# Turning, negating and sending the score maxima in two halves of two batches

## The chip, the cores and the metric

One core of a Trainium2 chip runs the kernel. The metric is the device time of one execution in microseconds. Of the kernel before, 3 runs give a median of 767.83 us (767.32 to 768.02).

## What is computed

A batch of 32 images and texts goes through one transformer block. Per batch element there are 25 image tokens (a 16x16 patch convolution of the first 80x80 pixels, plus position embeddings) and 128 text tokens (a quantised embedding table), 153 tokens of width 192. What matters here is the attention and the mixture of experts behind it:

```python
x = layernorm(h)
q, k, v = split_heads(x @ Wq.T + bq), split_heads(x @ Wk.T + bk), split_heads(x @ Wv.T + bv)   # 12 heads of 16
scores = q @ k.T / sqrt(16) + chebyshev_bias(alphas)          # per batch and head, 153 x 153
h = h + softmax(scores, axis=-1) @ v
y = layernorm(h)
h = h + expert_shared(y) + sum_over_3_experts(weight * expert(y))   # silu(y @ gate) * (y @ up) @ down, top 2 of 3
```

The softmax subtracts each row's maximum. The kernel computes that maximum itself, from scores that it makes a first time for nothing else.

## The kernel before, in words

**Groups.** The 32 batch elements are worked in 8 groups of 4 (`NB` = 4, `g` from 0 to 7). In a group the stages follow one another, and the down projections of group `g - 1` (20 units of three matmuls each, six passes in the trace, `down(n, u)`) are spread among the stages of group `g` to fill TensorE.

**Operands of the scores.** `q_stack` and `k_stack` hold for each head and each token a column of 128 rows: 96 rows of three-way bf16 splits of q and k, 30 rows for the bias and, in rows 126 and 127 of `q_stack` (`MAX0` = 126), the high and low part of minus the row maximum, against ones in `k_stack`. So a product over all 128 rows gives scores with the maximum already taken off.

**By-query stage.** For each group, 12 steps `s` (batch `s // 3`, four heads `s % 3`) compute scores over rows 0 to 125 only, queries on partitions: `txt_by_query(g, s)` (L1068, matmuls L1056) for the text queries into PSUM banks 0/1 and 2/3 in turn, and `img_by_query(g, b)` (matmuls L1064) for the image queries of a batch into banks 4 and 5, two batches at once, at steps 2 and 7 (`IMG_ROWS_AT`, L228). VectorE reduces them to maxima in `mx` (`maxima_txt`, L744; `maxima_img`, L751). Step `s` of the matmuls waits for the maxima of step `s - 2`, whose banks it takes. After the matmuls of steps 0 to 8, TensorE does one down unit of group `g - 1` (`down`, L1191), which VectorE adds up in `combine` (L841, L846) ahead of the maxima of the next step; VectorE also has the router's small operations (`gates`, L795 to L821) between steps 0 and 4. At step 10 TensorE computes the values of the image tokens (`values_all`), which waits for the tenth `combine`.

**The maxima's way to the stacks.** After step 11 and the values of batches 0 and 1, TensorE waits for all maxima and turns `mx` into bank 5 (L1238: 60 columns of maxima become 60 rows). ScalarE writes the negated high part to `neg_max` (`neg_high`, L571), VectorE the low part (`neg_low`, L756). SyncE's queue (`load_neg_max`, L343) then issues three stores of `neg_max` to a scratch array in HBM (L348, L351 twice), waits for them, and issues four loads, one for each batch, into rows 126 and 127 of `q_stack` (L356). Meanwhile TensorE does `pick_img_values` (L1047), the values of batches 2 and 3 and four more down units (three of them in a row at the end).

**By-key stage.** Again 12 steps: scores over all 128 rows with keys on partitions (`txt_by_key`, L1099; `img_by_key`, L1064), exponentials on ScalarE (`exps_a` L535, `exps_b` L541), and the products with the values (L1113, L1120). The first step of batch `b` waits for that batch's load (`nm_in[b].wait`). The gate and up projections (L998), the largest stage, follow.

**Order of the work.** Each engine's order is written out by hand: an engine goes through its own list, and a wait holds up all that stands behind it in that list. In group 0 there are no down units of an earlier group. There ScalarE also converts four late weight pieces (`high_weights(4)` to `(7)`, L576) between the values and the first exponential, and SyncE waits in `store_images` for two stores of image rows before it comes to `load_neg_max(0)`.

## Time and profile before

| | |
|---|---|
| median of 3 runs | 767.83 us |
| the profiled execution | 770.18 us |
| its span, first to last instruction | 768.4 us |
| TensorE busy, mean granted clock | 735.7 us (96%), 0.978 |
| VectorE busy | 494.8 us (64%) |
| ScalarE busy | 313.5 us (41%) |
| GpSimd busy | 129.7 us (17%) |
| DMA, mean | 56 GB/s |

PE is TensorE's matmuls and PEld its weight loads, DVE is VectorE, ACT ScalarE, POOL GpSimd, SP SyncE, SPq its queue of DMA issues. Matmuls overlap in the records, so a row's duration is longer than the time it keeps the engine; the distance from one start to the next tells that. The granted clock is 1.00 at the full 2.4 GHz and 0.50 at 1.2 GHz.

### The profile page before, as it was taken

The numbers are of one execution on the slowest core, as the hardware profiler recorded it, in microseconds if no ns is written. First come the engines' busy times: TensorE is split into PE (matmuls) and PEld (weight loads), VectorE is DVE, ScalarE is ACT, GpSimd is POOL, SyncE is SP. The second block draws the span as 40 slices with busy tenths as digits, with TensorE's granted clock in tenths as the row PEclk, the third lists the DMA queues.
The fourth block names the chain that finished last, engine by engine and source line by source line (L and its number), as shares of the span: only waits on it lengthen the run. The fifth ranks groups of instructions, "written<-read, shape, count | busy, mean of one in ns | idle before, by whom it ended". The sixth has DMA issues, their size and how long they took to land.

```text
span 768.4 us, 17106 instructions
## 1 busy us (share of the span) xinstructions
PE 735.7 (96%) x6548; PEld 654.1 (85%) x6548; DVE 494.8 (64%) x1503; ACT 313.5 (41%) x722; POOL 129.7 (17%) x178
## 2 busy tenths in 40 slices
PE   3888999999999999999999999999999999999988
PEld 1675799979998799978998799978999699987987
DVE  6555864878476863869457773868548783758433
ACT  2415562164523563154522554145621645235320
POOL 2234220310212120311203111201203102101000
PEclk8687999999999999999999999999999999999999
DMA  7780022100401013000311004000221004000000
GB/s 233 208 283 9 2 69 87 26 11 21 140 20 25 25 55 101 24 8 26 107 48 30 23 7 153 22 9 26 82 74 26 14 14 151 4 5 27 1 1 24
DMA packets 37932, 42.68 MB, mean 56 GB/s; under 512 B 9287, under 2 KB 34967, under 8 KB 37661
## 3 DMA queue, kind: packets, MB, share of 16 engines
q1 hardware_dynamic: 35403, 37.46, 16.0%
q0 software_dynamic: 1536, 3.15, 1.5%
q8 instruction: 52, 0.85, 0.4%
q10 hardware_dynamic: 912, 0.98, 0.4%
q14 instruction: 29, 0.24, 0.1%
HBM read 13.25 MB, written 4.73 MB: 23 GB/s over the span
## 4 chain that ended last, share of the span: by engine, by line
PE 75%; DVE 17%; issue 3%; DMA 2%; POOL 1%; ACT 1%; SPq 0%; ACTq 0%; DVEq 0%; POOLq 0%
PE ps L998 42%; PE ps L1191 12%; DVE mx L744 6%; PE ps L1099 4%; PE ps L1113 3%; PE ps L1120 3%; DVE mx L751 2%; PE ps L1015 2%; PE ps L1064 2%; PE ps L1008 2%; DVE h L846 2%; PE ps L1130 1%; DVE h L841 1%; PE ps L1056 1%; PE ps L1016 1%
## 5 line engine op out<-in xcount | busy, mean ns | idle before, releaser
L998 PE MATMUL ps<-x2t,w_hi 128*128 128x356 f32 (+1 forms) x1152 | 280.5, 309 | 0.0
L998 PE MATMUL ps<-x2t,w_lo 128*128 128x256 f32 (+1 forms) x768 | 223.9, 303 | 0.0
L998 PEld LDWEIGHTS ps<-x2t,w_hi 128*128 128x128 f32 x1152 | 197.3, 188 | 0.2
L1191 PE MATMUL ps<-w_down,hid 128*128 128x192 f32 (+1 forms) x960 | 183.1, 334 | 1.9 <-DVE h L841 1.9
L830 DVE TENSOR_TENSOR hid<-sg,ps 128x256 f32<-128x256 f32 (+1 forms) x192 | 90.8, 473 | 131.4 <-PE ps L998 110.0
L1191 PEld LDWEIGHTS ps<-w_down,hid 128*128 128x128 f32 (+1 forms) x960 | 154.1, 187 | 5.7 <-DVE h L841 2.2
L998 PEld LDWEIGHTS ps<-x2t,w_lo 128*128 128x128 f32 x768 | 144.3, 188 | 0.0
L566 ACT ACTIVATE sg<-ps 128x256 f32<-128x256 f32 (+1 forms) x192 | 81.3, 424 | 123.7 <-PE ps L998 119.2
L744 DVE TENSOR_REDUCE mx<-ps 128x4 f32<-128x612 f32 x96 | 73.8, 787 | 9.1 <-PE ps L1056 9.0
L846 DVE SCALAR_TENSOR_TENSOR h<-ps,rt,h 128x192 f32<-128x192 f32 (+1 forms) x120 | 49.8, 415 | 33.4 <-PE ps L1191 31.7
L535 ACT ACTIVATE hid<-ps 128x459 f32<-128x459 f32 x96 | 53.2, 554 | 31.8 <-PE ps L1099 22.5
L434 POOL DMA_INDIRECT tok<-in_table,token_ids x32 | 31.2, 975 | 187.4 <-issue 177.2
L541 ACT ACTIVATE hid<-ps 128x306 f32<-128x306 f32 x96 | 40.9, 427 | 43.3 <-PE ps L1064 40.0
L457 POOL TENSOR_TENSOR qk_parts<-qk_rest,qk_parts 128x306 bf16<-128x306 f32 x48 | 35.1, 755 | 103.2 <-ACT qk_parts L528 103.2
L448 POOL TENSOR_TENSOR var_eps<-mv,eps 128x1 f32<-128x1 f32 (+2 forms) x40 | 7.8, 196 | 245.5 <-DVE mv L700 245.5
L1113 PE MATMUL ps<-hid,v_img 128*128 128x153 f32 x192 | 46.4, 324 | 2.4 <-DVE ctxi L763 2.3
L1099 PE MATMUL ps<-q_stack,k_stack 128*128 128x153 bf16 x384 | 43.2, 237 | 3.9 <-DMA q_stack<-neg_max_scratch 3.9
L1056 PE MATMUL ps<-k_stack,q_stack 126*128 126x153 bf16 x384 | 42.7, 236 | 4.2 <-DVE mx L744 3.2
L1099 PEld LDWEIGHTS ps<-q_stack,k_stack 128*128 128x128 bf16 x384 | 24.8, 99 | 25.2 <-issue 18.1
L1120 PE MATMUL ps<-hid,v_txt 128*32 128x153 f32 x768 | 42.7, 298 | 0.0
L1056 PEld LDWEIGHTS ps<-k_stack,q_stack 126*128 126x128 bf16 x384 | 30.5, 99 | 12.8 <-DVE mx L744 8.0
L998 PE MATMUL ps<-x1t,w_hi 128*128 128x306 f32 x144 | 37.4, 325 | 1.0 <-DVE x1t L719 1.0
(130 smaller groups left out, 978.4 us busy)
## 6 DMA issues: line engine op xcount, KB each, us to landing
q_stack<-qk_parts SPq DMA_DIRECT2D x48, 160.0 KB, 2.7
k_stack<-qk_parts SPq DMA_DIRECT2D x45, 160.0 KB, 2.8
q_stack<-qk_parts SPq DMA_DIRECT2D x48, 80.0 KB, 2.1
hid<-in_w_split SPq DMA_DIRECT2D x8, 458.0 KB, 4.7
k_stack<-qk_parts SPq DMA_DIRECT2D x42, 80.0 KB, 2.0
out<-h SPq DMA_DIRECT2D x8, 384.0 KB
hid<-in_patches SPq DMA_DIRECT2D x4, 300.0 KB, 9.5
w_down<-in_w_down SPq DMA_DIRECT2D x1, 1152.0 KB, 8.2
```

Source lines behind the costliest of these rows:

```text
L535: nc.scalar.activation(prob[s % 2][:, 0:3 * S], ps[:, 3 * (s % 2), 0:3 * S], ACT.Exp, scale=0.25).then_inc(exp_a.handle, 1)
L541: nc.scalar.activation(prob[s % 2][:, 3 * S:5 * S], ps[:, 3 * (s % 2) + 1, 0:2 * S], ACT.Exp, scale=0.25).then_inc(exp_b.handle, 1)
L566: nc.scalar.activation(sg[:, j % 2, 0:n], ps[:, GU_BANKS[j % 3][0], 0:n], ACT.Silu).then_inc(silu_done.handle, 1)
L744: v.tensor_reduce(mx[:, c:c + 4].rearrange("p (k h) -> p k h", k=2), ps[:, bank:bank + 2, 0:2 * S].rearrange("p k (h c) -> p k h c", h=2), ...
L830: v.tensor_tensor(hid[:, ec, SHARE[hf]], sg[:, j % 2, 0:n], ps[:, GU_BANKS[j % 3][1], 0:n], ALU.mult).then_inc(hid_done.handle, 1)
L846: v.scalar_tensor_tensor(h2[r, t], ps[r, bank, 0:D], rt[r, 7, t, e - 1:e], h2[r, t], ALU.mult, ALU.add).then_inc(comb_done.handle, 1)
L998: ins = mm(out, l, r, start=(i == 0), stop=(i == 4))
L1056: ins = mm(ps[:, bank + i // 2, S * (i % 2):S * (i % 2 + 1)], left[rows, 4 * t + i, c:c + TXT], right[rows, 4 * t + i, c:c + S], start=Tru ...
L1099: ins = mm(ps[:, bank + i // 3, at:at + S], k_stack[:, 4 * t + i, c:c + TXT], q_stack[:, 4 * t + i, c:c + S], start=True, stop=True)
L1113: mm(ps[:, PV_BANK[s % 2], 0:S], v_img[:, s // QUADS, s % QUADS], prob[s % 2][:, 4 * S:5 * S], start=True, stop=False)
L1120: ins = mm(ps[32 * i:32 * i + 32, PV_BANK[s % 2], 0:S], v_txt[:, b, 4 * t + i], prob[s % 2][:, S * i:S * (i + 1)], start=False, stop=True)
L1191: ins = mm(ps[0:n_tok(t), bank, 0:D], hid[:, CH * e + c, tok_cols(t)], w_down[:, CH * e + c], start=(c == 0), stop=(c == CH - 1))
```

## The change

Maxima of batches 0 and 1 and of batches 2 and 3 get a plane of `mx` each (30 columns used in each). The first plane is turned by TensorE right after the text matmuls of step 6, into bank 4, and the second where the whole was turned before, into bank 5. Each half has its own `neg_high`, `neg_low`, three stores and two loads. ScalarE's first `neg_high` stands ahead of `img_values`; its second waits for the stores of the first half, since both write `neg_max`. VectorE's first `neg_low` follows the maxima of step 6. The image matmuls of batches 2 and 3 move from step 7 to step 8, and wait for the first half's bank to be read. SyncE's queue does the whole first half, then the whole second.

```diff
--- before.py
+++ after.py
@@ -116,9 +116,12 @@
         v_txt = sb("v_txt", [P, NB, HEADS, 32])
         v_img = sb("v_img", [P, NB, QUADS, P])
         pick = sb("pick", [P, NB, 32])
-        mx = sb("mx", [P, P])
-        NM = NB * HEADS + NB * QUADS
+        HB = NB // 2
+        NMT, NM = HB * HEADS, HB * (HEADS + QUADS)
+        mx = sb("mx", [P, 2, P])
         neg_max = sb("neg_max", [NM, 2, P], BF16)
+        TURN_BANK = [4, 5]
+        HALF0_AT = 6
 
 
         hid = sb("hid", [P, EC, TOK])
@@ -167,14 +170,14 @@
         xn1_done, x1t_done, x1_high, x1_split = count("xn1_done", T), count("x1t_done", T), count("x1_high", T), count("x1_split", T)
         xn2_done, x2t_done, x2_high, x2_split = count("xn2_done", T), count("x2t_done", T), count("x2_high", T), count("x2_split", T)
         qk_done, qk_high, qk_sub, qk_mid, qk_low = (count(n, 2 * QKC) for n in ("qk_done", "qk_high", "qk_sub", "qk_mid", "qk_low"))
-        nm_stored = count("nm_stored", 16 * 3)
+        nm_stored = count("nm_stored", 2 * 16 * 3)
         stacks_in = count("stacks_in", 16 * 24)
         v_mm, v_all_done, v_txt_done = count("v_mm", NB + 1), count("v_all_done", 1), count("v_txt_done", NB)
         x1i_done = count("x1i_done", 1)
         v_img_mm, v_img_done = count("v_img_mm", 1), count("v_img_done", 4)
         s1_txt, max_txt = count("s1_txt", NB * QUADS), count("max_txt", NB * QUADS)
         s1_img, max_img = count("s1_img", NB), count("max_img", NB)
-        mt_done, nm_high, nm_done = count("mt_done", 1), count("nm_high", 1), count("nm_done", 1)
+        mt_done, nm_high, nm_done = count("mt_done", 2), count("nm_high", 2), count("nm_done", 2)
         nm_in = [count(f"nm_in{b}", 16) for b in range(NB)]
         s2_a, s2_b, exp_a, exp_b, pv_done, pv_copied = (
             count(n, NB * QUADS) for n in ("s2_a", "s2_b", "exp_a", "exp_b", "pv_done", "pv_copied"))
@@ -225,7 +228,7 @@
 
         FIRST = 2 * T
         WITH_VALUES = FIRST + 4
-        IMG_ROWS_AT = {2: (0, 1), 7: (2, 3)}
+        IMG_ROWS_AT = {2: (0, 1), 8: (2, 3)}
         SLOT = [1, 3, 5, 10]
 
         def unit(u, tail=False):
@@ -340,19 +343,19 @@
                 for share, products in ((0, range(6)), (1, range(6)), (3, range(3))):
                     exchange_share(sp, 0, share, products)
 
-            def load_neg_max(n):
-
-                nm_high.wait(sp, n)
-                nm_done.wait(sp, n)
-                nb = NB * HEADS
-                sp.dma_start(nm_d[:, :, :, 0:TXT].rearrange("i b h c -> (b h) i c"), neg_max[0:nb]
+            def load_neg_max(n, half):
+
+                nm_high.wait(sp, n, half + 1)
+                nm_done.wait(sp, n, half + 1)
+                batches = slice(HB * half, HB * half + HB)
+                sp.dma_start(nm_d[:, batches, :, 0:TXT].rearrange("i b h c -> (b h) i c"), neg_max[0:NMT]
                              ).then_inc(nm_stored.handle, 16)
                 for i in range(2):
-                    sp.dma_start(nm_d[i, :, :, TXT:S].rearrange("b (t q) c -> (b t) q c", q=4),
-                                 neg_max[nb:NM, i].rearrange("t (q s) -> t q s", q=4)[:, :, 0:IMG]
+                    sp.dma_start(nm_d[i, batches, :, TXT:S].rearrange("b (t q) c -> (b t) q c", q=4),
+                                 neg_max[NMT:NM, i].rearrange("t (q s) -> t q s", q=4)[:, :, 0:IMG]
                                  ).then_inc(nm_stored.handle, 16)
-                nm_stored.wait(sp, n)
-                for b in range(NB):
+                nm_stored.wait(sp, n, 16 * 3 * (half + 1))
+                for b in range(HB * half, HB * half + HB):
                     sp.dma_start(q_stack[MAX0:P, :, PAD * b:PAD * b + S], nm_d[:, b]).then_inc(nm_in[b].handle, 16)
 
             def store_out(n):
@@ -399,7 +402,8 @@
 
             def group(g, first=False, left=2):
 
-                load_neg_max(g)
+                load_neg_max(g, 0)
+                load_neg_max(g, 1)
                 if left > 1:
                     load_ids(g + 2)
                     load_image(g + 2)
@@ -566,9 +570,11 @@
                 nc.scalar.activation(sg[:, j % 2, 0:n], ps[:, GU_BANKS[j % 3][0], 0:n], ACT.Silu
                                      ).then_inc(silu_done.handle, 1)
 
-            def neg_high(g):
-                mt_done.wait(act, g)
-                nc.scalar.activation(neg_max[:, 0], ps[0:NM, 5, 0:P], ACT.Copy, scale=-1.0
+            def neg_high(g, half):
+                mt_done.wait(act, g, half + 1)
+                if half:
+                    nm_stored.wait(act, g, 16 * 3)
+                nc.scalar.activation(neg_max[:, 0], ps[0:NM, TURN_BANK[half], 0:P], ACT.Copy, scale=-1.0
                                      ).then_inc(nm_high.handle, 1)
 
             def high_weights(i):
@@ -609,6 +615,7 @@
                 if first:
                     for n in range(1, G):
                         keep_image(n)
+                neg_high(g, 0)
                 img_values(g)
                 if first:
                     act.wait_ge(w_split, 2)
@@ -617,7 +624,7 @@
                     nc.scalar.activation(w_route[:, :, 4:8], w_lo[:, :, C_R:C_R + 4].bitcast(F32), ACT.Copy
                                          ).then_inc(route_low, 1)
                 values(g, [0, 1])
-                neg_high(g)
+                neg_high(g, 1)
                 values(g, [2, 3])
                 if first:
                     for i in range(4, 8):
@@ -740,20 +747,20 @@
             def maxima_txt(g, s):
                 b, t, bank = s // QUADS, s % QUADS, 2 * (s % 2)
                 s1_txt.wait(dve, g, s + 1)
-                c = HEADS * b + 4 * t
-                v.tensor_reduce(mx[:, c:c + 4].rearrange("p (k h) -> p k h", k=2),
+                c = HEADS * (b % HB) + 4 * t
+                v.tensor_reduce(mx[:, b // HB, c:c + 4].rearrange("p (k h) -> p k h", k=2),
                                 ps[:, bank:bank + 2, 0:2 * S].rearrange("p k (h c) -> p k h c", h=2), AX, ALU.max
                                 ).then_inc(max_txt.handle, 1)
 
             def maxima_img(g, b):
                 s1_img.wait(dve, g, b + 1)
-                c = NB * HEADS + QUADS * b
-                v.tensor_reduce(mx[:, c:c + QUADS], ps[:, 4 + b % 2, 0:QUADS * S].rearrange("p (t c) -> p t c", t=QUADS),
+                c = NMT + QUADS * (b % HB)
+                v.tensor_reduce(mx[:, b // HB, c:c + QUADS], ps[:, 4 + b % 2, 0:QUADS * S].rearrange("p (t c) -> p t c", t=QUADS),
                                 AX, ALU.max).then_inc(max_img.handle, 1)
 
-            def neg_low(g):
-                nm_high.wait(dve, g)
-                v.scalar_tensor_tensor(neg_max[:, 1], ps[0:NM, 5, 0:P], -1.0, neg_max[:, 0],
+            def neg_low(g, half):
+                nm_high.wait(dve, g, half + 1)
+                v.scalar_tensor_tensor(neg_max[:, 1], ps[0:NM, TURN_BANK[half], 0:P], -1.0, neg_max[:, 0],
                                        ALU.mult, ALU.subtract).then_inc(nm_done.handle, 1)
 
             def copy_ctx(g, s):
@@ -914,12 +921,14 @@
                     if not first and 0 < s < FIRST:
                         combine(g - 1, s)
                     maxima_txt(g, s)
+                    if s == HALF0_AT:
+                        neg_low(g, 0)
                     for b in IMG_ROWS_AT.get(s, ()):
                         maxima_img(g, b)
                     if not first:
                         for _, k in among_maxima(s):
                             gates(g - 1, k)
-                neg_low(g)
+                neg_low(g, 1)
                 values(g)
                 for i in range(4):
                     if left and i == 2:
@@ -1073,7 +1082,15 @@
                 scores_txt(q_stack, k_stack, slice(0, MAX0), s // QUADS, s % QUADS, 2 * (s % 2)
                            ).then_inc(s1_txt.handle, 1)
 
+            def turn_maxima(g, half):
+                max_txt.wait(pe, g, NB * QUADS // 2 * (half + 1))
+                max_img.wait(pe, g, HB * (half + 1))
+                nc.tensor.transpose(ps[:, TURN_BANK[half], 0:P], mx[:, half], ident[:]).then_inc(mt_done.handle, 1)
+
             def img_by_query(g, b):
+                if b == 2:
+                    nm_high.wait(pe, g, 1)
+                    nm_done.wait(pe, g, 1)
                 if g == 0 and b < 2:
                     img_copied.wait(pe, [6, 7][b] - 1)
                 if b >= 2:
@@ -1220,6 +1237,8 @@
                 stacks_in.wait(pe, g)
                 for s in range(NB * QUADS):
                     txt_by_query(g, s)
+                    if s == HALF0_AT:
+                        turn_maxima(g, 0)
                     for b in IMG_ROWS_AT.get(s, ()):
                         img_by_query(g, b)
                     if not first and s < FIRST - 1:
@@ -1233,9 +1252,7 @@
                 values(g, 0)
                 max_img.wait(pe, g, 3)
                 values(g, 1)
-                max_txt.wait(pe, g)
-                max_img.wait(pe, g)
-                nc.tensor.transpose(ps[:, 5, 0:P], mx[:], ident[:]).then_inc(mt_done.handle, 1)
+                turn_maxima(g, 1)
                 if first:
                     pe.wait_ge(late_loaded, 16 * 3)
                 pick_img_values(g)
```

## Rows read from the trace of the kernel before

**Rows 1.** The page's chain that ended last: share of the span by line.
```profile
PE ps L998 42%; PE ps L1191 12%; DVE mx L744 6%; PE ps L1099 4%; PE ps L1113 3%; PE ps L1120 3%; DVE mx L751 2%; PE ps L1015 2%; PE ps L1064 2%; PE ps L1008 2%; DVE h L846 2%; PE ps L1130 1%; DVE h L841 1%; PE ps L1056 1%; PE ps L1016 1%
```
**Rows 2.** Waits of TensorE: us in total, times, longest us.
```profile
PE ps L1099 <- DMA q_stack<-neg_max_scratch: 3.9, 2, 3.7
```
**Rows 3.** Timeline, group 0: start, us, engine, line, form, count, [idle before <-releaser].
```profile
63.11 3.52 ACT L576 ACTIVATE w_hi<-hid 128x916 fp32r<-128x916 f32 x4
...
66.50 0.67 PE L1099 MATMUL ps<-q_stack,k_stack 128*128 128x153 bf16 x4 [3.66 <-DMA q_stack<-neg_max_scratch]
...
67.17 0.55 ACT L535 ACTIVATE hid<-ps 128x459 f32<-128x459 f32 x1 [0.54 <-PE ps L1099]
```
**Rows 4.** Timeline, last downs and first by-key matmuls: group 4, then group 7.
```profile
414.77 3.11 PE L1191 MATMUL ps<-w_down,hid 128*128 128x192 f32 x18
...
418.15 0.43 PE L1099 MATMUL ps<-q_stack,k_stack 128*128 128x153 bf16 x4 [0.27 <-DMA q_stack<-neg_max_scratch]
...
679.75 3.11 PE L1191 MATMUL ps<-w_down,hid 128*128 128x192 f32 x18
...
682.70 0.43 PE L1099 MATMUL ps<-q_stack,k_stack 128*128 128x153 bf16 x4
```
**Rows 5.** Timeline, group 7, by-query steps 6 to 8, around the new turn.
```profile
668.78 0.43 PE L1056 MATMUL ps<-k_stack,q_stack 126*128 126x153 bf16 x4
668.82 0.78 DVE L744 TENSOR_REDUCE mx<-ps 128x4 f32<-128x612 f32 x1
...
669.04 1.19 PE L1191 MATMUL ps<-w_down,hid 128*128 128x192 f32 x6
...
669.85 0.79 DVE L744 TENSOR_REDUCE mx<-ps 128x4 f32<-128x612 f32 x1
...
670.07 0.43 PE L1056 MATMUL ps<-k_stack,q_stack 126*128 126x153 bf16 x4
...
670.55 0.41 DVE L846 SCALAR_TENSOR_TENSOR h<-ps,rt,h 128x192 f32<-128x192 f32 x1
...
670.94 1.24 PE L1191 MATMUL ps<-w_down,hid 128*128 128x192 f32 x6
...
671.58 1.17 DVE L751 TENSOR_REDUCE mx<-ps 128x3 f32<-128x459 f32 x2
...
672.66 0.41 DVE L846 SCALAR_TENSOR_TENSOR h<-ps,rt,h 128x192 f32<-128x192 f32 x1
```
**Rows 6.** Timeline, group 7, by-query steps 9 to 11.
```profile
673.82 0.25 PEld L1056 LDWEIGHTS ps<-k_stack,q_stack 126*128 126x128 bf16 x4 [0.30 <-DVE mx L744]
...
674.01 2.19 DVE L744 TENSOR_REDUCE mx<-ps 128x4 f32<-128x612 f32 x3
...
674.85 0.25 PEld L1056 LDWEIGHTS ps<-k_stack,q_stack 126*128 126x128 bf16 x4 [0.18 <-DVE mx L744]
```
**Rows 7.** Timeline, group 7: the turn, what follows it, and the two negations.
```profile
676.27 0.32 PE L1238 MATMUL ps<-ident,mx 128*128 128x128 f32 x1
...
676.52 1.13 PE L1047 MATMUL ps<-ctx_n,pick 100*32 100x48 f32 x32
...
676.70 0.26 ACT L571 ACTIVATE neg_max<-ps 60x128 bf16<-60x128 f32 x1
676.99 0.28 DVE L756 SCALAR_TENSOR_TENSOR neg_max<-ps,neg_max 60x128 bf16<-60x128 f32 x1 [0.79 <-ACT neg_max L571]
```
**Rows 8.** Chain of waits, group 0, by time: start, us, what.
```profile
61.67 0.92 SPq L351
62.63 1.94 DMA neg_max_scratch<-neg_max
64.59 1.78 DMA q_stack<-neg_max_scratch
```
**Rows 9.** Windows of group 0's by-key: PE, PEld, DVE, ACT, POOL busy, clock, DMA share.
```profile
66.50:73.50 7.00, 6.96 (x62) 4.07 (x62) 3.74 (x8) 3.69 (x9) 6.01 (x3) 0.51 0.07 15
74.00:81.00 7.00, 7.00 (x100) 4.52 (x99) 5.62 (x28) 5.49 (x12) 2.16 (x4) 1.00 0.00 0
```

## The prediction

> **What bounds the kernel now.** I read the chain that ended last first. TensorE's gate and up projections carry 42% of the span and the down projections 12%, but VectorE's maxima have 6% and 2% of their own [rows 1]: by-query is the place where two engines limit each other, and where this change puts its new work. Then TensorE's waits, to see what the maxima's trip costs: it waited for the loads of the maxima only twice in eight groups, 3.9 us in all, 3.7 of it once [rows 2]. The timeline shows the long wait in group 0, which has no down units to fill the time [rows 3]. The other is in group 4: from the start of the last three down units to by-key it takes 418.15 - 414.77 = 3.38 us, against 682.70 - 679.75 = 2.95 us in group 7, so 0.43 us are lost there, and none in the other six [rows 4]. So what the change can hide is 4.1 us at most, nearly all of it once.
>
> **What goes: the wait ahead of by-key.** In group 0 TensorE was free 3.66 us before 66.50, at 62.84. What is late next is ScalarE: its four weight conversions run from 63.11 to 66.63 and stand ahead of the first exponential, which came at 67.17 [rows 3]. TensorE can compute the first scores earlier, but the products with the values need the exponentials. These can move from 67.17 to about 66.66: a gain of 0.5 us, not 3.66. In group 4 the whole 0.43 us goes, since down units and not ScalarE stand ahead. Sum: -0.9 us. The second half's loads are first needed at step 6 of by-key, and the trip from the first long store issue to the landing takes 64.59 + 1.78 - 61.67 = 4.7 us [rows 8]. A by-key step has 18 matmul records and 100 of them pass in 7.0 us at full clock [rows 9], so six steps take 7.6 us, with downs on top: the trip stays hidden.
>
> SyncE's queue gets more to do. The two legs took 1.94 and 1.78 us for little data [rows 8], and now there are two such trips, three more stores per group, and the same four loads. The first trip lies beside by-query, the second beside the downs. What is queued behind them (next ids, image, output, exchange) is awaited only in later stages, so I take 0; without that cover it would be up to one trip, 4.7 us, in a group. ScalarE's second negation must not overwrite `neg_max` before the first stores are done; these are issued from about 670.9 and take 62.63 + 1.94 - 61.67 = 2.9 us and the issue of the first on top, so they are done before its place at 676.70 [rows 7, 8]. The Trainium skill (DMA: Bandwidth & Descriptors, Anatomy of one DMA) puts a fixed cost of about 2.0 us on each DMA whatever its size and advises elsewhere on the page to issue early and wait late; by that rule alone the change would pay the whole exposed wait, which is the second rival's case below. Its size agrees with the legs here.
>
> **What comes: a stop of TensorE in the middle of by-query.** This is in the seven groups that have down units; I work it out in group 7 [rows 5]. The text matmuls of step 6 start at 668.78 and the next down unit at 669.04. Now the turn stands between them, and it needs the maxima of step 5, the one before. Those start at 668.82 and end at 669.60. Before, only step 7's matmuls asked for them, at 670.07, one down unit later. TensorE restarts 0.04 us after maxima end (674.01 for step 9's start plus the 0.79 of one reduction gives 674.80, and the weights load at 674.85 [rows 5, 6]), so the turn starts near 669.66. It keeps TensorE 676.52 - 676.27 = 0.25 us [rows 7]. The down unit starts near 669.91 instead of 669.04: **+0.87 us**.
>
> ScalarE is idle then. Its negation follows the turn and takes 0.26 us, ending near 670.35; VectorE's takes 0.28 us [rows 7] and follows the maxima of step 6, which end at 670.64. So it doesn't wait, if ScalarE is prompt, and it lies in the time in which VectorE waits for the later down unit: I cost it at 0. Without that cover it is 0.28 us per group.
>
> Then it is carried on. The down unit takes 1.19 us, to 671.10, and VectorE's combine, which followed the maxima closely at 670.55, starts at 671.13: +0.58. The image matmuls are gone from step 7, so the next down unit starts 1.03 + 0.26 = 1.29 us after the last, at 671.20, and ends near 672.38, while VectorE is ready for its combine at 671.13 + (671.58 - 670.55) = 672.16: another 0.25 us. From there VectorE has the same work in another order, back to back: maxima of step 8, two image maxima, combine, maxima of step 9. Before, this stretch from 670.55 to 674.01 took 3.46 us; now step 9's maxima start at 671.13 + 3.46 + 0.25 = 674.84: **+0.83**. TensorE's last text matmuls wait for those maxima, before and after ([rows 6]: the last row), and behind them it works without a gap through values, turn and downs to by-key. So the 0.83 us reach the group's end. What is recovered is already in it: TensorE waited 0.30 and 0.18 us in steps 10 and 11 [rows 6], and the first of these falls away because the image maxima no longer come just ahead of step 8.
>
> Bounds for this term: if VectorE took nothing of it and only TensorE's queue counted, 0.87 - 0.48 = 0.39 us; if VectorE's negation also waited for ScalarE and was not covered, 0.83 + 0.28 = 1.11 us. I take 0.83, where each wait is read from rows. Times 7: **+5.8 us** (2.7 to 7.8).
>
> **Group 0** has no downs, and VectorE bounds by-query there. The turn asks for maxima that the next step's matmuls ask for anyway, so it adds its 0.25 us beside VectorE and perhaps 0.28 us of negation, and the moved image step fills a hole. ScalarE's second negation waits for the first half's stores, which stand on SyncE behind the image stores, and it holds up value copies; these have until 63.11, when the weight conversions start. I take 0, with -0.3 and +1.0 as ends.
>
> **Sum** against the profiled execution, 770.18 us (span 768.4): -0.9 + 5.8 + 0 = +4.9, so 775.1. The median of the runs is 767.83, 2.35 lower; from it the forecast is **772.7 us**, slower by 0.64%. Runs of this kernel can tell about 0.2% (1.5 us) from no change.
>
> **The rivals.** (a) The stop is mostly absorbed: TensorE loses 0.87 and gets back both waits of steps 10 and 11, so +2.7 - 0.9 = +1.8, 769.6 us. For it: those waits exist. Against: VectorE has no slack left from step 7 on. Chance 0.12.
>
> (b) Faster: the first by-key wait was the limit, and the turn finds its maxima ready. The place is the turn of step 6; it decides if step 5's maxima end before 669.04, where they end at 669.60 in the row. Then the downs don't move, and the -3.66 - 0.43 stay: 763.7 us. Both must hold, and both rows speak against. Chance 0.05.
>
> (c) The clock. In group 0 TensorE stood still 3.66 us ahead of by-key and then ran at a granted clock of 0.51 from 66.5 to 73.5, 1.2 GHz in nearly all of it; later it had 1.00 [rows 3, 9]. With scores computed early this idle time is cut in two. If the clock held 2.4 GHz, those 62 records would take about 7.0 x 62 / 100 = 4.3 us instead of 7.0: -2.7 us, 770.0. Against: some 3 us of waiting for ScalarE are left. The Trainium skill (TensorE: Matmul & The Clock Gate, What's actually happening) says that activity releases the throttle, which is the default; the fall after the idle stretch agrees, and no run here shows on which side this case falls. Chance 0.12.
>
> (d) More waits than I see: VectorE's negation on ScalarE, or ScalarE's on the stores in group 0. With +0.28 per group, +2.0: 774.7 us. Chance 0.11.
>
> (e) The new order is neutral, because the down unit and VectorE swap slack: within 0.2%, 767.8 us. Chance 0.03. The forecast has 0.57.
>
> **The numbers.** The likeliest case gives 772.7 us. The range from 769.8 to 775.0 takes in (c), (d) and the wider part of the forecast; left out are (b), (e) and most of (a). Over 769.4 us lie the forecast, (c), (d) and over half of (a): slower 0.86. Within 0.2% lie (e) and the rest of (a): 0.08. Faster 0.06: (b), and a little for what I overlook.
>
> **What would show it.** Right: the turn in the middle starts some 0.05 us after the end of step 5's maxima, with TensorE idle about half a microsecond before it in each of seven groups; the distance from one group's by-key to the next's grows from about 88.2 us ((682.70 - 418.15) / 3 [rows 4]) to about 89.0; no wait for the loads of the maxima at by-key; the first exponential of group 0 right behind the weight conversions. Wrong: the middle turn follows its matmuls without a gap, the groups keep 88.2 us, or VectorE waits for ScalarE at its first negation.

## The result

The changed kernel takes 771.65 us (median of 5 runs, 771.06 to 771.91) against 767.83 us of the kernel before (5 runs, 766.25 to 769.24): 3.8 us slower, ratio 1.005, 95% interval 1.0036 to 1.0064. Its profiled execution took 771.29 us with a span of 769.5 us. The profiled execution of before, 770.18 us, lay 2.35 us over its median, so the two spans are only 1.1 us apart, and the traces have to be compared stage by stage.

The forecast was 772.7 us with a range of 769.8 to 775.0.

### The profile page after: what moved, and what is told of

Read it like the earlier page. It is cut to its first block, busy times and chain, and to the rows that moved or that the text cites. A ratio compares the mean times of both kernels' runs of the same rounds, so it can differ in the third digit from the quotient of the medians.

```text
span 769.5 us, 17194 instructions
## 1 busy us (share of the span) xinstructions
PE 733.0 (95%) x6556; PEld 650.9 (85%) x6556; DVE 499.9 (65%) x1511; ACT 316.0 (41%) x730; POOL 130.3 (17%) x178
## 4 chain that ended last, share of the span: by engine, by line
PE 74%; DVE 17%; issue 3%; DMA 3%; ACT 1%; POOL 1%; SPq 0%; ACTq 0%; DVEq 0%; POOLq 0%
PE ps L1007 41%; PE ps L1208 13%; DVE mx L751 4%; PE ps L1116 3%; PE ps L1130 3%; PE ps L1137 2%; DVE mx L758 2%; PE ps L1024 2%; PE ps L1017 2%; PE ps L1073 2%; DVE h L853 1%; PE ps L1147 1%; DVE h L848 1%; DMA img_scratch<-xn 1%; PE ps L1056 1%
## 5 line engine op out<-in xcount | busy, mean ns | idle before, releaser
L1208 PE MATMUL ps<-w_down,hid 128*128 128x192 f32 (+1 forms) x960 | 181.1, 331 | 1.9 <-DVE h L848 1.9
L1116 PE MATMUL ps<-q_stack,k_stack 128*128 128x153 bf16 x384 | 42.9, 235 | 2.4 <-DMA q_stack<-neg_max_scratch 2.4
L1116 PEld LDWEIGHTS ps<-q_stack,k_stack 128*128 128x128 bf16 x384 | 24.7, 98 | 23.3 <-issue 13.7
L1065 PE MATMUL ps<-k_stack,q_stack 126*128 126x153 bf16 x384 | 40.8, 233 | 2.8 <-DVE mx L751 2.5
L1130 PEld LDWEIGHTS ps<-hid,v_img 128*128 128x128 f32 x192 | 30.4, 193 | 10.0 <-ACT hid L545 5.5
```

The source lines that it names most:

```text
L1065: ins = mm(ps[:, bank + i // 2, S * (i % 2):S * (i % 2 + 1)], left[rows, 4 * t + i, c:c + TXT], right[rows, 4 * t + i, c:c + S], start=Tru ...
L1116: ins = mm(ps[:, bank + i // 3, at:at + S], k_stack[:, 4 * t + i, c:c + TXT], q_stack[:, 4 * t + i, c:c + S], start=True, stop=True)
L1130: mm(ps[:, PV_BANK[s % 2], 0:S], v_img[:, s // QUADS, s % QUADS], prob[s % 2][:, 4 * S:5 * S], start=True, stop=False)
L1208: ins = mm(ps[0:n_tok(t), bank, 0:D], hid[:, CH * e + c, tok_cols(t)], w_down[:, CH * e + c], start=(c == 0), stop=(c == CH - 1))
```

## The profile after

First TensorE's waits in the changed kernel (us in total, times, longest), which answer [rows 2]:

```profile
PE ps L1088 <- DVE mx L751: 3.4, 8, 0.5
...
PE ps L1116 <- DMA q_stack<-neg_max_scratch: 2.4, 1, 2.4
...
PE ps L1130 <- ACT hid L545: 1.5, 1, 1.5
```

L1088 is the turn. TensorE waits for the maxima ahead of it 8 times, nearly half a microsecond each: the middle turn. By-key (L1116) has one wait left, in group 0; what held it is looked at below. The last row is TensorE's wait for the first exponentials of group 0. The wait of group 4 is gone, as its last downs and first by-key matmuls show against [rows 4] (timeline):

```profile
415.78 3.11 PE L1208 MATMUL ps<-w_down,hid 128*128 128x192 f32 x18
418.73 0.43 PE L1116 MATMUL ps<-q_stack,k_stack 128*128 128x153 bf16 x4
```

2.95 us from one to the other, where it was 3.38.

In the other traces of kernels that send the whole in groups 1 to 7, by-key comes between 0 and 0.7 us late in all, so the 0.43 is one draw of several.

Now the stop itself, group 7 of the changed kernel, by-query steps 6 to 11 (timeline: start, us, engine, line, form, count, [idle before <-releaser]); it answers [rows 5, 6]:

```profile
670.84 0.43 PE L1065 MATMUL ps<-k_stack,q_stack 126*128 126x153 bf16 x4
670.88 0.78 DVE L751 TENSOR_REDUCE mx<-ps 128x4 f32<-128x612 f32 x1
...
671.72 0.33 PE L1088 MATMUL ps<-ident,mx 128*128 128x128 f32 x1 [0.45 <-DVE mx L751]
...
671.88 1.14 PE L1208 MATMUL ps<-w_down,hid 128*128 128x192 f32 x6
671.91 0.78 DVE L751 TENSOR_REDUCE mx<-ps 128x4 f32<-128x612 f32 x1
672.08 0.27 ACT L577 ACTIVATE neg_max<-ps 30x128 bf16<-30x128 f32 x1 [1.64 <-PE ps L1088]
672.61 0.27 DVE L763 SCALAR_TENSOR_TENSOR neg_max<-ps,neg_max 30x128 bf16<-30x128 f32 x1
...
673.06 0.42 DVE L853 SCALAR_TENSOR_TENSOR h<-ps,rt,h 128x192 f32<-128x192 f32 x1 [0.18 <-PE ps L1208]
...
674.35 0.42 DVE L853 SCALAR_TENSOR_TENSOR h<-ps,rt,h 128x192 f32<-128x192 f32 x1 [0.17 <-PE ps L1208]
...
676.80 2.19 DVE L751 TENSOR_REDUCE mx<-ps 128x4 f32<-128x612 f32 x3
...
677.64 0.25 PEld L1065 LDWEIGHTS ps<-k_stack,q_stack 126*128 126x128 bf16 x4 [0.19 <-DVE mx L751]
```

The maxima of step 5 end at 671.66 and the turn starts 0.06 us later, after 0.45 us of idle TensorE. VectorE's negation at 672.61 follows its maxima without a wait and lies in time in which VectorE would have waited: even so 0.18 us are left until its combine at 673.06. Then it waits once more, 0.17 us. The turn keeps TensorE only 0.16 us ahead of the down unit (671.88 - 671.72), and the down unit starts 1.04 us behind its text matmuls instead of 0.26. From step 6's text matmuls to step 11's it is 677.64 - 670.84 = 6.80 us, where it was 674.85 - 668.78 = 6.07: +0.73 us.

The stretch from a group's first by-query matmul to its first by-key matmul, read in the timelines, says it for all groups; groups 1 to 7 agree within 0.01 us once the wait for the loads in single groups (0.1 to 0.5 us, group 4 mostly) is left out:

| kernel | groups 1 to 7, us | more than before |
|---|---|---|
| before | 22.29 | |
| the change | 23.02 | 0.73 |
| wait alone (e1) | 22.77 | 0.48 |
| turn alone (e2) | 22.29 | 0.00 |
| images at step 8 alone (e3) | 22.28 | 0.00 |
| turn behind the down unit (e5) | 22.61 | 0.32 |
| turn and negation at step 7 (e6) | 22.48 | 0.19 |

One more stretch differs, and it doesn't belong to the stages that were changed. From the last by-key's start to the end of the span the kernel before takes 85.7 us and the changed one 84.0. Both start the last down units after 1.9 us of idle TensorE; before, the granted clock then was 0.50 (1.2 GHz) for a while, and in the change it stayed at 1.00. Windows of the same stage, before and then after (stretch; busy us and count of PE, PEld, DVE, ACT and POOL; granted clock, DMA share, GB/s):

```profile
745.80:749.10 3.30, 3.30 (x12) 3.27 (x11) 0.40 (x2) 0.00 (x0) 0.00 (x0) 0.50 0.02 5
748.60:751.90 3.30, 3.30 (x22) 3.30 (x21) 1.07 (x3) 0.00 (x0) 0.00 (x0) 1.00 0.00 0
```

The traces of e0 to e4, e8 and e10 have the 85.7 us, those of e5, e6, e7 and e9 the 84.0. So all four kernels with halves in every group lack the slow stretch, but so does e7, which has the whole in groups 1 to 7. Whether these 1.7 us belong to the change stays open.

## The experiments: steady groups

**e0, the kernel before again.** No edit.

> The kernel before, unchanged, for a second trace. Its profiled execution was 2.35 us over its median, and the one of after 0.4 us under its own, so the two traces may not differ by the change alone in group 0. Theory: the steady groups repeat to 0.05 us (88.18 us from one by-key to the next), and group 0 differs from execution to execution by 1 to 2 us with the stretches in which the granted clock is 0.50. Rival: group 0 repeats too, and the 2.35 us lie elsewhere. Time: the same, ratio 1.000.

768.25 us, ratio 1.0006 (0.9992 to 1.0019). The steady groups repeat (22.29 us, 0.52 us more in group 4 and 0.17 in group 5). Group 0, from its first by-query matmul to group 1's, takes 82.40 us here and took 83.61 in the first trace. So the theory holds in its sizes, and group 0 must be read over several traces. The clock goes along with it: over the 14 us from the first by-query matmul it was 0.76 in the first trace and 0.88 in e0. Between all sessions single runs of the kernel before lay from 765.4 to 771.5 us.

**e1, the wait alone.**

```diff
                 for s in range(NB * QUADS):
                     txt_by_query(g, s)
+                    if not first and s == 6:
+                        max_txt.wait(pe, g, 6)
```

> The kernel before, and in groups 1 to 7 TensorE waits for the maxima of step 5 ahead of the down unit of step 6, with no turn there. Theory A (the stop is the cost): the down unit starts 0.6 us late, VectorE's combine behind it 0.33 us late, and the group ends 0.33 us later: 7 x 0.33 = +2.3 us, 770.1. Theory B (the added instructions are the cost, and the wait is filled by slack): 0, 767.8.

771.91 us, ratio 1.0044 (1.0026 to 1.0063): a wait without any added work costs as much in time, within the measurement, as the whole change. Per group it is 0.48 of the 0.73 us. Group 7 of e1, timeline:

```profile
670.65 0.43 PE L1056 MATMUL ps<-k_stack,q_stack 126*128 126x153 bf16 x4
670.69 0.79 DVE L744 TENSOR_REDUCE mx<-ps 128x4 f32<-128x612 f32 x1
...
671.53 1.24 PE L1191 MATMUL ps<-w_down,hid 128*128 128x192 f32 x6 [0.45 <-DVE mx L744]
671.72 0.79 DVE L744 TENSOR_REDUCE mx<-ps 128x4 f32<-128x612 f32 x1
...
672.82 0.42 DVE L846 SCALAR_TENSOR_TENSOR h<-ps,rt,h 128x192 f32<-128x192 f32 x1 [0.31 <-PE ps L1191]
```

The down unit starts 0.88 us behind its text matmuls, where 0.26 was the rule [rows 5]: +0.62. VectorE's combine comes 1.10 us after the start of the maxima ahead of it, where 0.70 was the rule: +0.40, and the group loses 0.48. Theory B is out. The size was 0.33 in the expectation, too small: the restarted down unit takes 1.24 us instead of 1.19, and the combine of the 100-row down unit comes 0.07 us later behind its maxima too (0.77 us after their start instead of 0.70).

**e2, the turn alone**, of a constant, so that it waits for nothing of step 5.

```diff
+                    if not first and s == 6:
+                        max_img.wait(pe, g, 2)
+                        nc.tensor.transpose(ps[:, 4, 0:P], ident[:], ident[:])
```

> The kernel before, and in groups 1 to 7 TensorE turns the constant identity into bank 4 ahead of the down unit of step 6; it needs no maxima of step 5, and nothing reads it. Theory A: the down unit starts 0.25 us late, which ends before VectorE is free for its combine at 670.55 (669.04 + 1.19 + 0.25 = 670.48), so 0 to +0.1 us per group, 767.8 to 768.5. Theory B: the slot is paid in full in each group, 7 x 0.25 = +1.75, 769.6.

Steady groups 22.29 us: the slot alone costs nothing, it ends before VectorE is free. The down unit starts only 0.39 us behind its text matmuls here (timeline, group 7), 0.13 later than before and not 0.25:

```profile
668.34 0.43 PE L1056 MATMUL ps<-k_stack,q_stack 126*128 126x153 bf16 x4
...
668.73 1.14 PE L1191 MATMUL ps<-w_down,hid 128*128 128x192 f32 x6
```

The time, 769.33 us, ratio 1.0017 (0.9999 to 1.0035), can't tell 0 from 1.75 us and its median lies nearer the rival's; the trace decides it.

Together with e1, 0.73 - 0.48 = 0.25 us of the change's loss are left, and e1 differs from the change by three things: the turn, the negation, and the images at step 8. The rows suggest how they combine. With the images gone from step 7, VectorE waits for TensorE at both combines of the change (0.18 and 0.17 us) where e1 has one such wait (0.31), so TensorE's 0.16 us for the turn are no longer covered. No run has the wait with just one of the three, so this split is not shown.

**e3, the images at step 8 alone.**

```diff
-        IMG_ROWS_AT = {2: (0, 1), 7: (2, 3)}
+        IMG_ROWS_AT = {2: (0, 1), 8: (2, 3)}
```

> The kernel before with the image matmuls and maxima of batches 2 and 3 at step 8 instead of 7, one part of the change alone. Theory A: VectorE has the same work in another order, so 0 per steady group; TensorE's wait of 0.30 us in step 10 goes, the one of step 11 stays; group 0 gains up to 0.3. 767.5 to 768.0. Theory C (the new order is the cost): most of the 0.73 us per group, +3 to +5 us.

767.24 us, ratio 0.9991 (0.9977 to 1.0005), steady groups 22.28: the new order costs nothing.

**e5, the turn behind the down unit.**

```diff
                     txt_by_query(g, s)
-                    if s == HALF0_AT:
-                        turn_maxima(g, 0)
...
                         down(g - 1, s + 1)
+                    if s == HALF0_AT:
+                        turn_maxima(g, 0)
```

> The change with the middle turn behind the down unit of step 6 instead of ahead of it. TensorE then finds the maxima of step 5 ready. Theory A with VectorE's chain as the bound: no stop, but the negation now follows a later turn, so VectorE waits for ScalarE about 0.1 us ahead of its 0.28 and its next combine is 0.4 to 0.5 us late: +3 us over the groups, less 1.5 in group 0 and 0.4 in group 4, 769.0. Theory D (only TensorE's stop counts): 0 per steady group, 766.0. Rival B (the doubled instructions cost wherever they stand): 0.73 per group, 771.5.

769.38 us, ratio 1.0026 (1.0013 to 1.004). Group 7, timeline:

```profile
670.29 0.78 DVE L751 TENSOR_REDUCE mx<-ps 128x4 f32<-128x612 f32 x1
670.50 0.27 PE L1088 MATMUL ps<-ident,mx 128*128 128x128 f32 x1
...
670.82 0.27 ACT L577 ACTIVATE neg_max<-ps 30x128 bf16<-30x128 f32 x1 [2.00 <-PE ps L1088]
...
671.11 0.28 DVE L763 SCALAR_TENSOR_TENSOR neg_max<-ps,neg_max 30x128 bf16<-30x128 f32 x1
671.32 0.40 DVE L853 SCALAR_TENSOR_TENSOR h<-ps,rt,h 128x192 f32<-128x192 f32 x1
```

No stop on TensorE, but VectorE's negation waits for ScalarE's and then has no cover: its combine comes 671.32 - 670.29 = 1.03 us after the maxima's start instead of 0.70, 0.33 more, and 0.32 more in the group. The expectation had 0.4 to 0.5. Theory D, that only TensorE's stop counts, is out.

**e6, turn and negation one step later.**

```diff
-        HALF0_AT = 6
+        HALF0_AT = 7
```

> The change with the middle turn, and VectorE's first negation, at step 7 instead of 6. The text matmuls of step 7 have already waited for the maxima that the turn needs, and ScalarE's negation is done before VectorE comes to its own behind the maxima of step 7. Theory A with VectorE's chain as the bound: 0.20 to 0.28 us per group for the negation alone, +1.4 to +2.0, less 1.9 for groups 0 and 4: 767.4 to 768.0. Theory D: 0 per steady group, 766.0. Rival B: 771.5.

768.02 us, ratio 0.9999 (0.9984 to 1.0014). Timeline, group 7:

```profile
669.30 0.28 PE L1088 MATMUL ps<-ident,mx 128*128 128x128 f32 x1
...
669.85 0.78 DVE L751 TENSOR_REDUCE mx<-ps 128x4 f32<-128x612 f32 x1
...
670.55 0.27 DVE L763 SCALAR_TENSOR_TENSOR neg_max<-ps,neg_max 30x128 bf16<-30x128 f32 x1
670.75 0.40 DVE L853 SCALAR_TENSOR_TENSOR h<-ps,rt,h 128x192 f32<-128x192 f32 x1
```

VectorE waits for nothing here; what is left is the negation itself on VectorE's path, 670.75 - 670.55 = 0.20 us, and 0.19 in the group. So one constant moved by one takes away three quarters of the loss per group. The other quarter, 7 x 0.19 = 1.3 us, is about what groups 0 and 4 give back in the traces, and the time is that of the kernel before.

## The experiments: group 0

Three distances in group 0, from the timelines: from the first by-query matmul to ScalarE's first weight conversion, from there to the first exponential, from there to group 1's first by-query matmul.

| kernel | to conversions | to exponential | to group 1 | sum |
|---|---|---|---|---|
| before | 15.84 | 4.06 | 63.71 | 83.61 |
| e0 | 14.41 | 3.80 | 64.19 | 82.40 |
| e1 | 16.24 | 4.20 | 63.90 | 84.34 |
| e2 | 16.26 | 3.68 | 64.16 | 84.10 |
| e3 | 14.86 | 3.93 | 63.62 | 82.41 |
| the change | 15.15 | 3.43 | 63.58 | 82.16 |
| e4 | 14.62 | 3.43 | 63.67 | 81.72 |
| e5 | 14.88 | 3.42 | 63.94 | 82.24 |
| e6 | 15.46 | 3.42 | 63.45 | 82.33 |
| e9 | 14.51 | 3.43 | 63.64 | 81.58 |

The first five send the maxima whole, the last five in halves. The means are 83.37 and 82.01 us: 1.36 us less. Of that 0.51 is in the second column, and that is clear: the four conversions take 3.52 us, and with halves the exponential follows directly, every time, where it came 0.25 to 0.77 us later without them. The other 0.60 and 0.26 lie within the spread of either kind.

The 0.60 goes along with TensorE's clock. Over the 14 us from the first by-query matmul the granted clock was 0.76 in four of the five with the whole (before, e1, e2, e3: 15.80 us to the conversions in the mean) and 0.88 in e0 (14.41) and in all five with halves (14.92). At the same clock the halves are no shorter, against one trace. So nothing here shows that by-query of group 0 gains by the change.

**e4, the change in group 0 only**; groups 1 to 7 as before. The main lines of the edit:

```diff
-                load_neg_max(g, 0)
-                load_neg_max(g, 1)
+                if first:
+                    load_neg_max(g, 0)
+                    load_neg_max(g, 1)
+                else:
+                    load_whole(g)
...
-                    if s == HALF0_AT:
+                    if first and s == HALF0_AT:
                         turn_maxima(g, 0)
```

> The change in group 0 only; groups 1 to 7 turn, negate and send the whole as before, with the images at step 7. Theory A (the stop costs 0.73 us in each of groups 1 to 7 and nothing else does; group 0 gains): 88.17 us from by-key to by-key, group 0 shorter by 1.0 to 1.5 us, so 766.4 to 766.9 against 767.9. Rival: group 0's gain is its clock's chance and not the change's, 767.9.

767.68 us, ratio 0.9996 (0.9981 to 1.0011). The steady groups are back at 22.29 us, which settles where the loss was. Group 0 is shorter in the trace, but the time doesn't show it: the median lies at the rival's 767.9 and not at 766.4 to 766.9, while the interval reaches to -1.5 us, so a gain of 1.0 to 1.5 us is neither shown nor excluded.

**e7, e4 with two of the four conversions moved behind the exponentials of steps 1 and 2; e8, that move alone in the kernel before.**

```diff
-                    for i in range(4, 8):
+                    for i in range(4, 6):
                         high_weights(i)
...
                         exps_b(g, s)
+                    if first and s in (1, 2):
+                        high_weights(5 + s)
```

> The change in group 0 only, and ScalarE's conversions of weight pieces 6 and 7 moved behind the exponentials of steps 1 and 2. Theory A (with the maxima there early, ScalarE's four conversions are what is late next): two conversions of 0.88 us leave the path, so the first exponential of group 0 comes 1.3 to 1.8 us earlier than in the variant without the move (18.05 us after the first by-query matmul there), directly behind the second conversion; 765.9 to 766.5 if it lasts. Rival E (something else, the image loads or a product, is late next as well): less than 0.5 us earlier.

> The kernel before with the same move of two conversions alone. Theory A: the loads of the maxima hold the first scores until 3.7 us after the values, so the first exponential doesn't come earlier than about 0.4 us: 767.5 to 767.9, and TensorE's wait for the loads in group 0 stays 3 us or more. Rival F (only the conversions were ever late): 1.3 to 1.8 us earlier, 766.3.

e8: 767.84 us, ratio 1.0001 (0.9987 to 1.0015). Its conversions and first exponential, in the timeline:

```profile
60.43 1.81 ACT L576 ACTIVATE w_hi<-hid 128x916 fp32r<-128x916 f32 x2
64.63 0.55 ACT L535 ACTIVATE hid<-ps 128x459 f32<-128x459 f32 x1 [2.38 <-PE ps L1101]
```

ScalarE is now idle for 2.38 us, since the loads hold the first scores: in the kernel before two waits stand side by side, and taking one away gives nothing. With the loads early, in e7, the same move gives 766.32 us, ratio 0.9979 (0.9967 to 0.9991). But the first exponential came 17.47 us after the first by-query matmul, 0.58 earlier than in e4 and neither 1.3 to 1.8 nor under 0.5: the time fell where theory A had it, the mechanism is half of rival E's. The timeline of e7 names what was late next:

```profile
62.29 0.27 ACT L601 ACTIVATE neg_max<-ps 30x128 bf16<-30x128 f32 x1 [2.81 <-DMA neg_max_scratch<-neg_max]
```

ScalarE's second negation waited 2.81 us for the first half's stores. The changed kernel has the same wait. Its chain of waits through group 0 (start, us, what):

```profile
47.96 9.89 DMA img_scratch<-xn
57.85 0.02 issue
57.86 0.30 SPq L351
...
58.21 0.92 SPq L354
59.13 0.04 issue
59.17 1.82 DMA neg_max_scratch<-neg_max
...
61.07 0.27 ACT neg_max L577
61.34 0.42 ACT v_txt L605 x2
61.76 1.93 ACT w_hi L582 x3
```

The half that was ready near 53.4 is first issued at 57.86, since SyncE stands in `store_images` until the image rows have landed, 9.89 us after their issue; its stores are done at 61.0, and only then may the second half overwrite `neg_max`. VectorE's copies of the image values stand behind that wait too; they end at 63.08, and by-key starts at 63.26. The waits above put its 2.4 us down to the loads, which were issued at 61.00: both came within 0.2 us of each other, and in e5 and e6 by-key starts 0.06 us behind the last copy. So loads and copies hold by-key side by side, and both stand behind `store_images`.

**e9, the change without that wait**: the second half's columns of `mx` are moved by 32, so that it is turned and negated into rows 32 to 61.

```diff
-                if half:
-                    nm_stored.wait(act, g, 16 * 3)
-                nc.scalar.activation(neg_max[:, 0], ps[0:NM, TURN_BANK[half], 0:P], ACT.Copy, scale=-1.0
+                nc.scalar.activation(neg_max[32 * half:32 * half + NM, 0], ps[32 * half:32 * half + NM, TURN_BANK[half], 0:P], ACT.Copy, scale=-1.0
...
-                c = HEADS * (b % HB) + 4 * t
+                c = 32 * (b // HB) + HEADS * (b % HB) + 4 * t
```

> The change, with the second half negated into rows 32 to 61 of its buffer, so that ScalarE no longer waits for the first half's stores. Theory G (in group 0 that wait, 2.3 us in the changed kernel's trace, is the next one on the way: the stores stand behind the image stores on SyncE's queue, and behind the wait stand VectorE's value copies, on which by-key waits): the wait is gone, the weight conversions start right behind the value copies, 0.7 us or more earlier against the first by-query matmul (15.15 us after it in the changed kernel, near 14.4 here), and the time is 0.5 to 1.2 us below the change's: 770.5 to 771.1. Rival: the conversions start no earlier, 771.6. Groups 1 to 7 keep 88.9 us in either.

The wait is gone and the conversions start 14.51 us after the first by-query matmul, 0.64 earlier than in the change. That alone doesn't carry theory G: e4, which has the wait (0.86 us in its trace), has 14.62. The time is 771.65 us, ratio 1.0043 (1.0027 to 1.0059), the same as the change's and above the 770.5 to 771.1 expected. A gain of half a microsecond can't be told in it, so the rival stands.

**e10, e7 with rows of its own for the second half.** The edits of e7 and e9 together.

> The change in group 0 only, two weight conversions moved behind the first exponentials, and the second half negated into rows of its own. Theory G: in the variant without own rows ScalarE waited 2.8 us for the stores and TensorE 2.7 us ahead of by-key, so 0.5 to 2 us of them go; 764.5 to 766.0 against 767.7 before. Rival: the first half's loads, behind the same image stores, hold by-key anyway, so nothing is gained over 766.3.

765.48 us against 768.29 in the same session, ratio 0.9962 (0.9948 to 0.9976): faster than both kernels, by 2.8 us against the one before. The first exponential follows the second conversion directly (timeline):

```profile
61.85 1.81 ACT L604 ACTIVATE w_hi<-hid 128x916 fp32r<-128x916 f32 x2
63.56 0.54 ACT L558 ACTIVATE hid<-ps 128x459 f32<-128x459 f32 x1
```

and group 0 takes 79.82 us. The three distances of the runs with the moved conversions:

| kernel | to conversions | to exponential | to group 1 | sum |
|---|---|---|---|---|
| e8 | 14.23 | 4.20 | 63.62 | 82.05 |
| e7 | 15.52 | 1.96 | 63.74 | 81.22 |
| e10 | 14.69 | 1.71 | 63.41 | 79.82 |

The ratio is 0.9962 against e7's 0.9979, with intervals that overlap, so what the rows of its own add to e7 is not clear of noise. TensorE's clock differs too. Windows of e10, from 62 us on (busy time and count of each engine, granted clock, DMA share, GB/s):

```profile
62.00:68.00 6.00, 3.80 (x50) 2.37 (x50) 3.79 (x6) 5.63 (x10) 5.11 (x3) 1.00 0.10 20
68.00:74.00 6.00, 5.19 (x77) 3.24 (x76) 5.54 (x21) 4.05 (x10) 3.83 (x4) 1.00 0.01 3
```

The first by-key steps in the changed kernel:

```profile
64.00:71.00 7.00, 5.47 (x54) 3.25 (x52) 6.40 (x10) 4.32 (x9) 7.00 (x4) 0.52 0.08 16
```

In the change the first by-key steps ran at 1.2 GHz nearly throughout; in e10 they ran at the full 2.4 GHz. What TensorE did before: in the changed kernel it computed the first scores at 63.26 and stood idle for another 1.5 us until the exponentials; in e10 the exponentials were there 0.9 us after by-key began at 62.67. The full clock was worth little: from the first exponential to group 1 it is 63.41 us in e10, and 63.74 and 63.62 in e7 and e8, which have the same order there and a clock of 0.76 and 0.54 from 63 to 70 us. That is 0.2 to 0.3 us at most.

## Why the prediction was right, point by point

- **The stop.** Right in place and mechanism. The turn starts 0.06 us behind the maxima and TensorE idles 0.45 us before it. e1 shows that the wait alone costs 0.48 of the 0.73 us, e2 that the slot alone costs nothing; the 0.25 us that come with both are not split by any run. The size was 0.83 us per group. The term that was too large is the first: the combine came 2.22 us after the text matmuls of step 6 (673.06 - 670.84) instead of 1.77, so +0.45 and not +0.58, because the turn keeps TensorE 0.16 us ahead of a down unit, not the 0.25 read where image values follow it, and the unit takes 1.14 us and not 1.19. The second part, from that combine to the maxima of step 9, took 3.74 us instead of 3.46: +0.28, where the working had +0.25.
- **The negation on VectorE at 0.** Right: it is covered in the change. Without the cover it costs 0.19 us (e6), less than the 0.28 of the bound, since VectorE's instructions overlap.
- **The order of the images at 0.** Right (e3).
- **Groups 0 and 4.** The 0.43 us of group 4 came. The 0.5 us for the exponentials of group 0 came, 0.51 in the mean. By-query of group 0, taken at 0 with +1.0 and -0.3 as ends, was 0.6 us shorter in the mean, but along with a higher clock; the change's own part stays open. Its warned-of wait of ScalarE for the stores is there (2.3 us); what it costs lies within the spread of the traces (e9).
- **The sum.** The forecast added +4.9 us and +3.8 were measured. From the traces, 7 x 0.73 = 5.1, less 0.4 and 1.4, plus 0.34 us: +3.7. That it meets the +3.8 so closely is partly luck: 0.9 of the 1.4 us of group 0 are not shown to be the change's, and without them the sum is +4.5. The 1.7 us at the kernel's end are left out, and with them counted as well as the 1.4 it is +2.0. The measured interval is 2.8 to 4.9 us. The 0.34 us are in group 1 only, between its by-key and group 2's by-query, in all four kernels with halves in every group (66.2 instead of 65.9 us); TensorE waits there 0.4 us for VectorE's split of `x1t` in the changed kernel's trace. Its cause stays open.
- **The rivals.** (a), at 769.6, is out with the 0.73. (b), the faster case, failed on both rows it named, and it is the case that follows from the Trainium skill (DMA: Bandwidth & Descriptors, Rules for kernel authors), that a DMA's fixed cost overlaps if it is issued early and waited for late. In group 0 the early issue was worth 0.5 us, because another wait stood beside it (e8, e7). The 2.0 us that the prediction took from that page are given there for DMAs that GpSimd issues; the legs of this case, 1.8 to 1.9 us, are SyncE's. (c), the clock, did not come in the change (0.52) and came in e10, where the idle time was cut short; but there it was worth 0.2 to 0.3 us and not the 2.7 that the rival was priced at. By the Trainium skill (TensorE: Matmul & The Clock Gate, What's actually happening) activity releases the throttle; these two windows agree. The end of the kernel shows that idle time alone doesn't decide it: after the same 1.9 us of it the clock was 0.50 in the kernel before and 1.00 in the changed one.

## What to carry to other kernels

A step moved to an earlier place in an engine's list brings its wait along: ask which instruction asked for the same event before, and what stands between the two. Here one down unit stood between, and the loss per group went from 0.73 to 0.19 us when the turn was put behind the matmuls that had waited already, and the negation one step later with it. And before a wait is hidden, ask what is late next beside it: in group 0 three things stood side by side. The loads alone (e4) or the conversions alone (e8) gave nothing that could be measured, both together 1.4 us (e7), and with rows of its own for the second half 2.8 us (e10), though the step from e7 to e10 is within noise.

## What the runs showed of the hardware that was not expected

Stores of 375 and 75 KB into HBM, issued behind the 1.15 MB of `w_down` and the last weight pieces, were seen as done only 9.89 us after the second one's issue, though the small stores right after took 1.82. In the seven traces with halves in group 0, from 8.6 to 10.3 us pass between that issue and the issue of the first maxima store. The small stores were not slow themselves: the SyncE queue issued them only after it had seen the large ones done. And one extra instruction of 0.27 us on VectorE cost 0.19 to 0.20 us of its path, since its neighbours overlap it.
